# Gated cross-attention with an expert layer on 8 cores: each unit's row of maxima is copied by VectorE instead of ScalarE

## The chip, the cores and the metric

One Trainium2 chip, 8 cores, one launch. Each core takes 128 of the 1024 tokens (one half of one of four batches) with the whole context of its batch; the cores don't talk to each other. The metric is the device time in microseconds of the slowest core.

## What is computed

The reference, cut to what matters here:

```python
q = (xn @ Wq).reshape(b, n, 16, 64).transpose(0, 2, 1, 3) * 64 ** -0.5
kv = cn @ Wkv                        # one head of keys and values for all 16 heads of queries
k, v = kv[..., :64], kv[..., 64:]
attn = softmax(einsum('bhid,bjd->bhij', q, k), axis=-1)      # 512 context rows j
out = einsum('bhij,bjd->bhid', attn, v).reshape(b, n, 1024) @ Wo
out = out + silu(gate) * h @ Wff2    # h, gate = xn @ Wff1
x = x + tanh(g_xattn) * out
x = x + tanh(g_ffn) * (routed experts, 4 of 8, and a shared one)
```

`xn` and `cn` are layer norms of the tokens and of the context. Everything is fp32 at its interface.

## The kernel before, in words

Five engines run programs of their own, written out by hand and held together by semaphores: TensorE (PE), VectorE (DVE), ScalarE (ACT), GpSimd (POOL) and the DMA queue of SyncE (SP). Each engine takes its program in the written order, so where an operation stands in it also says what it is behind.

The 16 heads are worked in 8 units of two heads, and each unit in two chunks of 256 context rows (chunk n = 2u or 2u + 1). The queries are split into a high fp16 part and the rest, also fp16 (`qa`, `qb`), and the keys alike (`ka`, `kb`). Queries are projected in three batches: units 0 and 1, units 2 to 4, units 5 to 7. For each batch ACT writes the highs (`query_highs`, L479 to L485) and DVE the lows (`query_lows`, L651 to L660).

For the softmax the kernel subtracts each query's maximum over the context before the exponential, and it does that within the matmul. For unit u:

- PE, `row_scores(u)` (L263 to L270, operations recorded at L239): scores with queries in the partitions, 128x1024, into the two banks of `bM`. It waits until DVE has read the unit before out of them.
- DVE, `maxima(u)` (L662 to L665): the maxima of the two heads, `mx`.
- PE, `rows_of_maxima(u)` (L272 to L280, recorded at L239 as ident,mx): two small matmuls that turn the two columns into one row of 256 in PSUM, `bC`. They wait for the row of the unit before to be copied (`crow_ready`).
- the copy, `row_of_maxima(u)` (L487 to L490): that row, 1x256, fp32 in PSUM, to fp16 in row 64 of `qb`, against which row 64 of `kb` holds -1. It raises `crow_ready`.
- PE, `scores(n)` (L282 to L306): scores with the context in the partitions, first `ka` by `qa` (L293), then `kb` by `qb` (L304), which takes the maxima off in the same sum. Ahead of L304 of a unit's first chunk PE waits for `crow_ready`.
- ACT, `exponentiate(n)` (L496 to L504): two exponentials of the bank, one to fp32 (L501), one to fp16 (L503). POOL subtracts one from the other for the low part (L229); for chunk 13 DVE does.
- PE, `outputs(u)` (L308 to L345, products at L339, L341 and L343): probabilities by values into PSUM; DVE, `normalise(u)` (L667 to L674): reciprocal of the sums and product; PE transposes (L355), ACT copies to `oT` (L494).

PE's loop (L407 to L425) runs for each u: scores(2u+1), rows_of_maxima(u+1), row_scores(u+2), scores(2u+2), transpose_output(u-2), outputs(u-1). In u = 0 feed_forward(0) stands behind scores(1) and feed_forward(1) behind scores(2); their gates are ACT's L509 and DVE's `gate` (L676 to L681, with L679 first). Ahead of the loop stand row_scores(0), the projections of batches 1 and 2, rows_of_maxima(0), row_scores(1) and scores(0).

ACT's program around the change: highs of batch 1, row_of_maxima(0), highs of batch 2, and then for each u exponentiate(2u), row_of_maxima(u+1), exponentiate(2u+1), oT(u-2), with the gates' tanh in u = 0 and 1.

DVE's: maxima(0), values' lows (L688), lows of batch 1, maxima(1), lows of batch 2, and then for each u maxima(u+2), a gate in u = 0 and 1, normalise(u-1). In u = 6, where no maxima are left, two small operations on the values (L698, L699) stand in their place and the low part of chunk 13 follows.

SP issues the loads, the copy of the high queries to `qb` for batches 1 and 2 by DMA (L199), and the store.

Of the kernel before, what the change touches and what calls it, by code (L numbers as in the profile page):

```python
# [5 lines left out]
P = 128  # L6
# [4 lines left out]
ACT = mybir.ActivationFunctionType  # L11
# [6 lines left out]
def flamingo_gated_moe(nc, x, ctx_in, par, wq_d, wf1_d, wof2_d, wgus_d, wd_d, wds_d, out, dims):  # L18

    J, H, DH, FF, E, I = dims["J"], dims["H"], dims["DH"], dims["FF"], dims["E"], dims["I"]  # L20
# [7 lines left out]
    UNITS = H // 2  # L28
# [3 lines left out]
    OW = DH + 1  # L32
# [17 lines left out]
    with ExitStack() as stack:  # L50
        def sb(name, shape, dt=F32):
            return stack.enter_context(nc.sbuf_tensor(name, shape, dt))

        def sem(name):
            return stack.enter_context(nc.semaphore(name))
# [7 lines left out]
        bC, bX = bank[6], bank[7]  # L63
# [39 lines left out]
        qb = sb("qb", [OW, H, P], F16)  # L103
# [26 lines left out]
        sg, us, h = sb("sg", [P, E, I]), sb("us", [P, EP, I]), sb("h", [P, E, I])  # L130
# [24 lines left out]
        crow_done, crow_ready = sem("crow_done"), sem("crow_ready")  # L155
# [319 lines left out]
        def _(act):  # L475
# [3 lines left out]
            def query_highs(i):  # L479
                a, b = QBATCH[i]  # L480
                act.wait_ge(q_done, i + 1)
                o = bQ[i][:, 0:(b - a) * P].rearrange("p (u q) -> p u q", q=P)
                for h in range(2):
                    last = nc.scalar.activation(qa[0:DH, 2 * a + h:2 * b:2, :], o[h * DH:(h + 1) * DH, :, :], ACT.Copy)  # L484
                last.then_inc(qh_ready, 1)  # L485

            def row_of_maxima(u):  # L487
                act.wait_ge(crow_done, u + 1)
                nc.scalar.activation(qb[DH:OW, 2 * u:2 * u + 2, :], bC[0:1, 0:2 * P].rearrange("p (h q) -> p h q", h=2),  # L489
                                     ACT.Copy).then_inc(crow_ready, 1)  # L490

            def output_transposed(u):
                act.wait_ge(t_done, u + 1)
                nc.scalar.activation(oT[:, u, :], (bC if u == UNITS - 1 else bX)[:, 0:P], ACT.Copy).then_inc(oT_ready, 1)  # L494

            def exponentiate(n):  # L496

                act.wait_ge(s_done, n + 1)
                if n >= PSLOTS:
                    act.wait_ge(o_done, (n - PSLOTS) // 2 + 1)  # L500
                last = nc.scalar.activation(p32[:, n % PSLOTS, :], bank_of(n), ACT.Exp, scale=SM_SCALE)  # L501
                if n < SPLIT:
                    last = nc.scalar.activation(ph[:, n % PSLOTS, :], bank_of(n), ACT.Exp, scale=SM_SCALE)  # L503
                last.then_inc(p_done, 1)  # L504

            def gates_tanh(half):

                act.wait_ge(f_done, half + 1)
                nc.scalar.activation(th[:, half, :, :], b_f[half][:, 0:2 * P].rearrange("p (i q) -> p i q", i=2), ACT.Tanh,  # L509
                                     scale=0.5).then_inc(th_ready, 1)  # L510
# [13 lines left out]
            for t in range(CT):  # L524
# [14 lines left out]
            nc.scalar.activation(vm[:, :, 0:DH], b_v[:, 0:JT * DH].rearrange("p (t d) -> p t d", d=DH),  # L539
                                 ACT.Copy).then_inc(vh_ready, 1)  # L540
            query_highs(1)
            row_of_maxima(0)
            query_highs(2)
            for u in range(UNITS):
                exponentiate(2 * u)
                if u == 0:
                    gates_tanh(0)
                if u + 1 < UNITS:
                    row_of_maxima(u + 1)
                if u == 1:  # L550
                    gates_tanh(1)
                exponentiate(2 * u + 1)
                if u >= 2:
                    output_transposed(u - 2)
# [30 lines left out]
        def _(dve):  # L585
            done = [0]

            def step(ins):

                done[0] += 1  # L590
                ins.then_inc(chain, 1)
                dve.wait_ge(chain, done[0])
# [58 lines left out]
            def query_lows(i):  # L651
                a, b = QBATCH[i]
                dve.wait_ge(qh_ready, i + 1)
                o = bQ[i][:, 0:(b - a) * P].rearrange("p (u q) -> p u q", q=P)
                for h in range(2):
                    hs = slice(2 * a + h, 2 * b, 2)
                    last = nc.vector.tensor_tensor(qa[DH:P, hs, :], o[h * DH:(h + 1) * DH, :, :], qa[0:DH, hs, :], ALU.subtract)  # L657
                last.then_inc(ql_ready, 1)
                if i == 0:
                    nc.vector.tensor_copy(qb[0:DH, 2 * a:2 * b, :], qa[0:DH, 2 * a:2 * b, :]).then_inc(qb_ready, 1)  # L660

            def maxima(u):  # L662
                hs = slice(2 * u, 2 * u + 2)
                dve.wait_ge(m_done, u + 1)
                nc.vector.tensor_reduce(mx[:, hs], bM, AX_X, ALU.max).then_inc(mx_ready, 1)  # L665

            def normalise(u):  # L667
                dve.wait_ge(o_done, u + 1)
                if u >= 2:
                    dve.wait_ge(t_done, u - 1)  # L670
                o = b_o[u][:, 0:2 * OW].rearrange("p (h w) -> p h w", w=OW)
                step(nc.vector.reciprocal(rden[:, u % 2, :], o[:, :, DH]))
                nc.vector.tensor_tensor(on[:, u % 2, :, :], o[:, :, 0:DH],
                                        rden[:, u % 2, :].unsqueeze(2).broadcast_to([P, 2, DH]), ALU.mult).then_inc(on_ready, 1)  # L674

            def gate(half):  # L676
                dve.wait_ge(th_ready, half + 1)
                g, h = (b_f[half][:, i * 2 * P:(i + 1) * 2 * P].rearrange("p (i q) -> p i q", i=2) for i in range(2))
                step(nc.vector.scalar_tensor_tensor(ag[:, half, :, :], th[:, half, :, :], 1.0, g, ALU.add, ALU.mult))  # L679
                nc.vector.scalar_tensor_tensor(ffT[:, 2 * half:2 * half + 2, :], h, 0.5, ag[:, half, :, :], ALU.mult,  # L680
                                               ALU.mult).then_inc(ff_ready, 1)  # L681
# [5 lines left out]
            dve.wait_ge(vh_ready, 1)  # L687
            nc.vector.tensor_tensor(vm[:, :, OW:VW], b_v[:, 0:JT * DH].rearrange("p (t d) -> p t d", d=DH), vm[:, :, 0:DH],  # L688
                                    ALU.subtract).then_inc(vl_ready, 1)
            query_lows(1)  # L690
            maxima(1)
            query_lows(2)
            for u in range(UNITS):
                if u + 2 < UNITS:
                    maxima(u + 2)
                elif u + 2 == UNITS:

                    nc.vector.memset(v32[:, :, DH:OW], 1.0).then_inc(v32_ready, 1)  # L698
                    nc.vector.tensor_tensor(v32[:, :, 0:DH], vm[:, CT:JT, 0:DH], vm[:, CT:JT, OW:VW], ALU.add).then_inc(v32_ready, 1)  # L699
                for n in (2 * u, 2 * u + 1):  # L700
                    if n in DVE_LOWS:
                        dve.wait_ge(p_done, n + 1)
                        dve.wait_ge(o_done, (n - PSLOTS) // 2 + 1)
                        nc.vector.tensor_tensor(pl[:, n % PSLOTS, :], p32[:, n % PSLOTS, :], ph[:, n % PSLOTS, :],
                                                ALU.subtract).then_inc(pl_dve, 1)
                if u < 2:
                    gate(u)
                if u >= 1:
                    normalise(u - 1)
            normalise(UNITS - 1)  # L710


# [115 lines left out]
```

## Time and profile before

| | us |
|---|---|
| three runs, median (lowest to highest) | 55.29 (53.34 to 55.48) |
| the profiled execution | 53.68 |
| its span, slowest core | 51.9 |
| spans of the cores 0 to 7 | 51.9, 50.9, 51.3, 51.1, 50.8, 51.9, 51.9, 50.3 |
| busy on core 5: PE, ACT, DVE, POOL | 44.2, 36.9, 30.7, 18.4 |

The span runs from the first to the last instruction of a core; what the execution takes more, 1.8 us, lies around it. Times of rows are from the start of the span of core 5, one of the three slowest. A group of matmuls with x2 is shown with the end of its last, which is modelled; where the length of such a row overlaps the start of the next, the distance from start to start tells what a matmul cost.

### The profile page before, as it was taken

Reading aid. Unit: us, or ns where it says so; the run is one execution under the profiler, and the core shown is the slowest. Engines: PE = TensorE matmul, PEld = TensorE weight load, DVE = VectorE, ACT = ScalarE, POOL = GpSimd, SP = SyncE. Lnnn points to the kernel's source line nnn. Section 1 sums busy time; section 2 is a strip of 40 time slices with the busy share of each in tenths; the row PEclk is TensorE's granted clock in tenths of the full one; section 3 lists DMA queues with packets and bytes.
Section 4 is the critical chain, followed back from the end, with each engine's and each line's share of the span. In section 5 each row is a group of like instructions: output and inputs, shape, how many; then the busy total and the mean of one; then the engine's idle time right before and its main releaser. Section 6 shows DMA issues by size and latency. Waiting matters only on the chain.

```text
span 51.9 us, 1158 instructions; the slowest of 8 cores (50.3 to 51.9 us)
## 1 busy us (share of the span) xinstructions
PE 44.1 (85%) x417; PEld 29.6 (57%) x417; DVE 30.2 (58%) x86; ACT 37.0 (71%) x83; POOL 18.5 (36%) x29
## 2 busy tenths in 40 slices
PE   3999750798898999989999999999999789958910
PEld 0333130796677677647484858899997174406700
DVE  3109940059999998996474748635231645887220
ACT  0743870199999999999999999998862299936000
POOL 4700000000000859698979797944400000050000
PEclk9999999999999999999999999999999999999999
DMA  0499397999622300000000000000000000000001
GB/s 0 126 234 120 107 330 226 322 339 327 232 86 60 76 0 0 13 0 0 0 0 0 19 0 6 0 0 13 0 0 0 0 0 0 0 0 0 0 0 51
DMA packets 1685, 3.49 MB, mean 67 GB/s; under 512 B 208, under 2 KB 1040, under 8 KB 1680
## 3 DMA queue, kind: packets, MB, share of 16 engines
q1 hardware_dynamic: 1392, 3.25, 22.1%
q10 hardware_dynamic: 288, 0.17, 1.1%
q8 instruction: 3, 0.05, 0.4%
q14 instruction: 2, 0.02, 0.1%
HBM read 3.16 MB, written 0.07 MB: 62 GB/s over the span
## 4 chain that ended last, share of the span: by engine, by line
PE 45%; ACT 21%; DMA 15%; DVE 8%; issue 4%; SPq 2%; DVEq 0%
PE ps L239 19%; DMA wq<-in_wq 15%; PE ps L304 6%; ACT p L501 5%; ACT ph L503 5%; PE ps L293 5%; PE ps L341 3%; PE ps L339 3%; PE ps L343 3%; ACT L569 2%; DVE mx L665 2%; ACT qb L489 2%; PE ps L355 2%; PE ps L336 2%; DVE qa L657 2%
## 5 line engine op out<-in xcount | busy, mean ns | idle before, releaser
L229 POOL TENSOR_TENSOR pl<-p,ph 128x512 f16<-128x512 f32 x14 | 16.1, 1158 | 18.3 <-ACT ph L503 18.3
L665 DVE TENSOR_REDUCE mx<-ps 128x2 f16<-128x1024 f32 x8 | 9.8, 1222 | 2.3 <-PE ps L239 2.3
L501 ACT ACTIVATE p<-ps 128x512 f32<-128x512 f32 x16 | 9.7, 607 | 0.2
L239 PE MATMUL ps<-warm 128*16 128x512 f16 x28 | 8.4, 457 | 0.9 <-POOL warm L208 0.9
L503 ACT ACTIVATE ph<-ps 128x512 f16<-128x512 f32 x15 | 9.1, 608 | 0.0
L341 PE MATMUL ps<-vm,ph 128*128 128x64 f16 x60 | 6.4, 195 | 0.0
L304 PE MATMUL ps<-qb,kb 65*128 65x256 f16 x32 | 6.1, 272 | 0.3 <-ACT qb L489 0.2
L339 PE MATMUL ps<-vm,ph 128*128 128x65 f16 x60 | 6.3, 193 | 0.0
L343 PE MATMUL ps<-vm,pl 128*128 128x65 f16 x60 | 6.3, 192 | 0.0
L293 PE MATMUL ps<-qa,ka 128*128 128x256 f16 x32 | 6.1, 272 | 0.0
L239 PEld LDWEIGHTS ps<-warm 128*16 128x16 f16 x28 | 2.7, 103 | 5.6 <-issue 2.9
L339 PEld LDWEIGHTS ps<-vm,ph 128*128 128x128 f16 x60 | 5.7, 97 | 0.2
L341 PEld LDWEIGHTS ps<-vm,ph 128*128 128x128 f16 x60 | 5.6, 97 | 0.1
L343 PEld LDWEIGHTS ps<-vm,pl 128*128 128x128 f16 x60 | 5.6, 99 | 0.0
L657 DVE TENSOR_TENSOR qa<-ps,qa 64x384 f16<-64x384 f32 (+1 forms) x6 | 3.1, 511 | 3.2 <-ACT qa L484 3.1
L239 PE MATMUL ps<-ka,qa 128*128 128x512 f16 x16 | 4.8, 383 | 0.1
L484 ACT ACTIVATE qa<-ps 64x384 f16<-64x384 f32 (+1 forms) x6 | 2.7, 448 | 2.7 <-PE ps L239 2.6
L239 PE MATMUL ps<-xnT,wq 128*128 128x128 f32 x16 | 2.2, 281 | 2.3 <-DMA wq<-in_wq 2.3
L234 POOL TENSOR_TENSOR h<-sg,us 128x256 f32<-128x256 f32 x1 | 0.8, 767 | 8.5 <-ACT sg L573 8.5
L304 PEld LDWEIGHTS ps<-qb,kb 65*128 65x128 f16 x32 | 2.7, 97 | 1.7 <-issue 1.3
L293 PEld LDWEIGHTS ps<-qa,ka 128*128 128x128 f16 x32 | 2.7, 97 | 1.7
L239 PEld LDWEIGHTS ps<-xnT,wq 128*128 128x128 f32 x16 | 2.0, 191 | 2.6 <-DMA wq<-in_wq 2.5
(118 smaller groups left out, 75.2 us busy)
## 6 DMA issues: line engine op xcount, KB each, us to landing
wof<-in_wof SPq DMA_DIRECT2D x1, 768.0 KB, 10.8
wgus<-in_wgus SPq DMA_DIRECT2D x1, 580.0 KB, 11.7
wq<-in_wq SPq DMA_DIRECT2D x1, 512.0 KB, 7.7
wf<-in_wf SPq DMA_DIRECT2D x1, 512.0 KB, 8.6
cs<-in_ctx SPq DMA_DIRECT2D x2, 128.0 KB, 3.0
wd<-in_wd SPq DMA_DIRECT2D x1, 256.0 KB, 10.8
qb<-qa SPq DMA_DIRECT2D x2, 96.0 KB, 2.0
pars<-in_par ACTq DMA_DIRECT2D x1, 103.0 KB, 3.2
```

What stands on the lines that cost most here:

```text
L229: nc.gpsimd.tensor_tensor(pl[:, n % PSLOTS, :], p32[:, n % PSLOTS, :], ph[:, n % PSLOTS, :], ALU.subtract).then_inc(pl_ready, 1)
L239: return nc.tensor.matmul(o, l, r, start=start, stop=stop)
L293: nc.tensor.matmul(o[:, i * 2 * P:(i + 1) * 2 * P], ka[:, k0:k0 + P], qa[:, hs, :], start=(i == 0), stop=False, skip_group_check=True)
L304: last = nc.tensor.matmul(o[:, i * 2 * P:(i + 1) * 2 * P], kb[:, k0:k0 + P], qb[:, hs, :], start=False, stop=True, skip_group_check=True)
L339: nc.tensor.matmul(o[:, ones], ph[:, n % PSLOTS, c0:c0 + P], vm[:, t, 0:OW], start=first, stop=False, skip_group_check=True)
L341: nc.tensor.matmul(o[:, h * OW:h * OW + DH], ph[:, n % PSLOTS, c0:c0 + P], vm[:, t, OW:VW], start=False, stop=False, skip_group_check=True)
L343: last = nc.tensor.matmul(o[:, ones], pl[:, n % PSLOTS, c0:c0 + P], vm[:, t, 0:OW], start=False, stop=end, skip_group_check=True)
L484: last = nc.scalar.activation(qa[0:DH, 2 * a + h:2 * b:2, :], o[h * DH:(h + 1) * DH, :, :], ACT.Copy)
L501: last = nc.scalar.activation(p32[:, n % PSLOTS, :], bank_of(n), ACT.Exp, scale=SM_SCALE)
L503: last = nc.scalar.activation(ph[:, n % PSLOTS, :], bank_of(n), ACT.Exp, scale=SM_SCALE)
L657: last = nc.vector.tensor_tensor(qa[DH:P, hs, :], o[h * DH:(h + 1) * DH, :, :], qa[0:DH, hs, :], ALU.subtract)
L665: nc.vector.tensor_reduce(mx[:, hs], bM, AX_X, ALU.max).then_inc(mx_ready, 1)
```

## The change

The function `row_of_maxima` leaves ACT's program and is written for DVE, with the same operands, the same wait and the same semaphore. Its calls leave the two places in ACT's program. On DVE, row_of_maxima(0) stands behind the values' lows and ahead of the lows of batch 1; row_of_maxima(u+1) stands first in iteration u of the loop, directly ahead of maxima(u+2), and in u = 6 ahead of the memset of L698. Nothing else is changed.

```diff
--- before.py
+++ after.py
@@ -484,11 +484,6 @@
                     last = nc.scalar.activation(qa[0:DH, 2 * a + h:2 * b:2, :], o[h * DH:(h + 1) * DH, :, :], ACT.Copy)
                 last.then_inc(qh_ready, 1)
 
-            def row_of_maxima(u):
-                act.wait_ge(crow_done, u + 1)
-                nc.scalar.activation(qb[DH:OW, 2 * u:2 * u + 2, :], bC[0:1, 0:2 * P].rearrange("p (h q) -> p h q", h=2),
-                                     ACT.Copy).then_inc(crow_ready, 1)
-
             def output_transposed(u):
                 act.wait_ge(t_done, u + 1)
                 nc.scalar.activation(oT[:, u, :], (bC if u == UNITS - 1 else bX)[:, 0:P], ACT.Copy).then_inc(oT_ready, 1)
@@ -539,14 +534,11 @@
             nc.scalar.activation(vm[:, :, 0:DH], b_v[:, 0:JT * DH].rearrange("p (t d) -> p t d", d=DH),
                                  ACT.Copy).then_inc(vh_ready, 1)
             query_highs(1)
-            row_of_maxima(0)
             query_highs(2)
             for u in range(UNITS):
                 exponentiate(2 * u)
                 if u == 0:
                     gates_tanh(0)
-                if u + 1 < UNITS:
-                    row_of_maxima(u + 1)
                 if u == 1:
                     gates_tanh(1)
                 exponentiate(2 * u + 1)
@@ -664,6 +656,11 @@
                 dve.wait_ge(m_done, u + 1)
                 nc.vector.tensor_reduce(mx[:, hs], bM, AX_X, ALU.max).then_inc(mx_ready, 1)
 
+            def row_of_maxima(u):
+                dve.wait_ge(crow_done, u + 1)
+                nc.vector.tensor_copy(qb[DH:OW, 2 * u:2 * u + 2, :],
+                                      bC[0:1, 0:2 * P].rearrange("p (h q) -> p h q", h=2)).then_inc(crow_ready, 1)
+
             def normalise(u):
                 dve.wait_ge(o_done, u + 1)
                 if u >= 2:
@@ -687,10 +684,13 @@
             dve.wait_ge(vh_ready, 1)
             nc.vector.tensor_tensor(vm[:, :, OW:VW], b_v[:, 0:JT * DH].rearrange("p (t d) -> p t d", d=DH), vm[:, :, 0:DH],
                                     ALU.subtract).then_inc(vl_ready, 1)
+            row_of_maxima(0)
             query_lows(1)
             maxima(1)
             query_lows(2)
             for u in range(UNITS):
+                if u + 1 < UNITS:
+                    row_of_maxima(u + 1)
                 if u + 2 < UNITS:
                     maxima(u + 2)
                 elif u + 2 == UNITS:
```

## Rows read from the trace of the kernel before

**Rows 1.** The page of the slowest core: busy time, granted clock, chain's shares, ACT's costliest line.
```profile
PE 44.2 (85%) x417; PEld 29.7 (57%) x417; DVE 30.7 (59%) x86; ACT 36.9 (71%) x83; POOL 18.4 (36%) x29
...
PEclk9999999999999999999999999999999999999999
...
PE 45%; ACT 17%; DMA 15%; DVE 11%; issue 6%; SPq 2%; DVEq 0%
...
L501 ACT ACTIVATE p<-ps 128x512 f32<-128x512 f32 x16 | 9.7, 609 | 0.2
```

**Rows 2.** The chain that ended last, in order: start us, length us, what.
```profile
22.21 0.38 ACT qb L489
```

**Rows 3.** PE in order of time: start, length, engine, line, output<-inputs, idle before.
```profile
13.86 0.27 PE L239 MATMUL ps<-ident,mx 128*1 128x128 f16 x2
...
16.61 0.27 PE L239 MATMUL ps<-ident,mx 128*1 128x128 f16 x2 [0.16 <-DVE mx L665]
...
17.26 0.38 PE L293 MATMUL ps<-qa,ka 128*128 128x256 f16 x2
17.48 0.38 PE L304 MATMUL ps<-qb,kb 65*128 65x256 f16 x2
...
19.99 0.38 PE L304 MATMUL ps<-qb,kb 65*128 65x256 f16 x2
...
22.13 0.38 PE L293 MATMUL ps<-qa,ka 128*128 128x256 f16 x2
...
22.73 0.38 PE L304 MATMUL ps<-qb,kb 65*128 65x256 f16 x2 [0.22 <-ACT qb L489]
...
23.76 0.19 PE L343 MATMUL ps<-vm,pl 128*128 128x65 f16 x1
...
24.32 0.27 PE L239 MATMUL ps<-ident,mx 128*1 128x128 f16 x2
...
24.97 0.38 PE L293 MATMUL ps<-qa,ka 128*128 128x256 f16 x2
...
25.38 0.38 PE L304 MATMUL ps<-qb,kb 65*128 65x256 f16 x2
...
30.69 0.38 PE L304 MATMUL ps<-qb,kb 65*128 65x256 f16 x2
```

**Rows 4.** DVE in order of time, same columns.
```profile
14.17 1.13 DVE L657 TENSOR_TENSOR qa<-ps,qa 64x384 f16<-64x384 f32 x2
15.33 1.23 DVE L665 TENSOR_REDUCE mx<-ps 128x2 f16<-128x1024 f32 x1
16.59 1.12 DVE L657 TENSOR_TENSOR qa<-ps,qa 64x384 f16<-64x384 f32 x2
17.74 1.23 DVE L665 TENSOR_REDUCE mx<-ps 128x2 f16<-128x1024 f32 x1
...
19.97 1.22 DVE L665 TENSOR_REDUCE mx<-ps 128x2 f16<-128x1024 f32 x1 [0.22 <-PE ps L239]
21.11 0.41 DVE L679 SCALAR_TENSOR_TENSOR ag<-th,ps 128x256 f32<-128x256 f32 x1
...
21.89 0.16 DVE L672 RECIPROCAL rden<-ps 128x2 f32<-128x2 f32 x1
...
22.33 1.22 DVE L665 TENSOR_REDUCE mx<-ps 128x2 f16<-128x1024 f32 x1
23.99 0.17 DVE L672 RECIPROCAL rden<-ps 128x2 f32<-128x2 f32 x1 [0.44 <-PE ps L343]
```

**Rows 5.** DVE by line and shape: count, busy us, mean ns of one, idle before.
```profile
L648 DVE TENSOR_SCALAR cnT<-ps,pars 128x256 f32<-128x256 f32 x1 | 0.5, 544 | 0.8 <-PE ps L260 0.8
...
L688 DVE TENSOR_TENSOR vm<-ps,vm 128x256 f16<-128x256 f32 x1 | 0.4, 406 | 0.0
...
L660 DVE COPY qb<-qa 64x512 f16<-64x512 f16 x1 | 0.3, 285 | 0.0
```

**Rows 6.** POOL in order of time, one unit's two subtractions.
```profile
26.42 2.30 POOL L229 TENSOR_TENSOR pl<-p,ph 128x512 f16<-128x512 f32 x2 [0.35 <-ACT ph L503]
```

## The prediction

> **What bounds the kernel now.** First the page of the slowest core [rows 1]: TensorE (PE) is busy 85% of the span, ScalarE (ACT) 71%, VectorE (DVE) 59%, and in the chain that ended last PE holds 45%, ACT 17%, DVE 11%. The shares are averages over stages, so the stage of the change is read for itself, about 13.9 to 34 us from the span's start. There ACT hardly idles (0.2 us ahead of all sixteen L501 exponentials, same rows), and the chain runs through ACT's copy of the row of maxima and from it into the kb,qb products of L304 [rows 2, 3]. So far ACT looks like the bound.
>
> Second, PE in order of time [rows 3]. PE stands still for that copy only where a gap shows between L293 and L304 of one chunk. Undisturbed they are 0.22 us apart (17.26, 17.48). Chunk 6: 22.13, then 22.73, a stall of 22.73 - 22.35 = 0.38. Chunk 8: 24.97, then 25.38, a stall of 0.19. The next two units repeat it: from 25.38 to 30.69 is 5.31, or 2.65 each, like 22.73 to 25.38; without the stall a unit is 2.65 - 0.19 = 2.46. So four waits are in reach, 0.38 + 3 x 0.19 = 0.96 us; the units before and after don't wait for it (17.48 and 19.99 follow without a gap). PE is the second bound, right beneath ACT.
>
> Third, DVE in order of time [rows 4]. In the steady units it has room: it idles 0.44 us ahead of the reciprocal at 23.99. Early it has none: from 14.17 to about 19.7 the lows of batch 1, maxima(1), the lows of batch 2, maxima(2) and the gates follow each other without a gap, and PE's rows_of_maxima(1) at 16.61 waits for maxima(1), which ends 15.33 + 1.23 = 16.56; semaphore to start is 0.05.
>
> **The change part by part.** Removed from ACT: 8 copies of 0.38 us [rows 2], 3.0 us. ACT isn't then on the path of the steady units: 2.65 - 0.40 (0.38 and a gap) = 2.25 against PE's 2.46. What is late next there is PE itself. POOL follows with 2.30 for its two subtractions per unit [rows 6], under 2.46, so it doesn't become the bound either.
>
> Added to DVE: 8 copies of 1x256, fp32 in PSUM to fp16. The trace of before has no such copy on DVE. The nearest row is 128x256 fp16 from fp32 PSUM, a tensor_tensor of 406 ns [rows 5]; on another number of partitions with the same length I take the same time. From above: 544 ns, the L648 tensor_scalar of that length out of PSUM. From below: 285 ns, DVE's COPY of 512 fp16 elements between SBUF tiles. I take 0.41 us, and 0.44 us as the distance to the next start, since it has the type, the source and the length.
>
> The Trainium skill (VectorE: DVE Perf Modes, "Mode 2×_2P — use both read ports for one tensor") says that the double-rate mode of fp32 copies needs SBUF at both ends, as PSUM has one read port. Rows 5 alone would also allow the quick COPY's 285 ns; by it the forecast below would gain 0.37 us less delay, by the rule it stays.
>
> The order on DVE decides the rest, because DVE takes its program in order. Here is each copy's place.
>
> Copy(0) stands ahead of the lows of batch 1. rows_of_maxima(0) ends 13.86 + 0.27 = 14.13 [rows 3], so it starts 14.17, where the lows start now, and ends 14.58. Scores(0) wants it at about 14.7 as now: no loss on PE. But the DVE chain behind it moves by 0.44: lows of batch 1 at 14.61, maxima(1) at 15.77, lows of batch 2 at 17.03. PE's rows_of_maxima(1) moves from 16.61 to 17.05.
>
> Copy(1) is the costly one. It stands ahead of maxima(2), but that is behind the lows of batch 2. PE has delivered the row at 17.32; DVE begins the lows at 17.03 and reaches the copy only where maxima(2) stood, 17.74 + 0.44 = 18.18. It ends 18.59, and L304 of chunk 2, in order on PE, runs at 18.64 in place of 17.48: **1.16 us late**. Behind it in PE's queue wait feed_forward(1), scores(3), rows_of_maxima(2) and row_scores(3); ACT's exponentials have nothing to do meanwhile. SP's and POOL's queues aren't passed: no DMA moves.
>
> Copy(2): maxima(2) runs from 18.62, the gate behind it takes 1.14 from maxima to gate and 0.78 for the gate (19.97, 21.11, 21.89 in rows 4), so DVE is free at 20.54. rows_of_maxima(2) comes at about 20.28 to 20.55. Copy(2) runs 20.60 to 21.01, and chunk 4's L304 wants it at 19.99 + 1.16 = 21.15. Hidden, with 0.09 to spare.
>
> Copy(3): maxima(3) starts when row_scores(3) is through, 19.97 + 1.16 = 21.13; then gate(1) at 22.27, normalise(0) at 23.05, and the copy 0.44 later (21.89 to 22.33 in rows 4) at 23.49, ending 23.90. Chunk 6 wants it at 22.35 + 1.16 = 23.51 and gets it at 23.95. Against 22.73 that is **1.22 us late**.
>
> Copies (4) to (7): from the last product of an outputs stage (23.76, L343) the reciprocal starts 0.23 later (23.99), normalise ends at 0.72, rows_of_maxima starts at 0.56 (24.32) and ends at 0.83. The copy runs 0.87 to 1.28, ready at 1.33. L304 wants it at 24.97 + 0.22 - 23.76 = 1.43. Hidden with 0.10 to spare, in the time that DVE idles for row_scores. So the three waits of units 3 to 5 go, 3 x 0.19 = 0.58 with rounding (5.31 + 2.65 against 3 x 2.46). From 30.69 on PE runs without such waits now, and will.
>
> Sum: +1.22 - 0.58 = +0.64 us. The profiled execution took 53.68 us (span 51.9 and 1.8 around it): 54.32, +1.2%. That execution lies 1.6 us under the median of the three runs, 55.29; by that measure it is 55.29 + 0.64 = **55.93 us**, which I give. Two per cent, about what a measurement of this kernel can tell from no change, is 1.1 us.
>
> Size of the error: the copy's length enters three times up to 23.95 (copies 0, 1, 3). With 285 ns it is 3 x 0.12 = 0.37 less: +0.27. With 544 ns it is 3 x 0.13 = 0.40 more, and a steady copy is ready at 0.87 + 0.54 + 0.05 = 1.46 against 1.43, so each of four units loses 0.03: 0.64 + 0.40 + 0.12 = about +1.15. PE will idle in two pieces of some 0.6 us, ahead of 17.05 and of 18.64; the granted clock stayed at full speed through all slices with PE at 85% [rows 1], and I price no loss of clock for so short pieces, which is an assumption.
>
> **The rivals.** The costless copy, on the other side: ACT is the bound (for it: the chain of rows 2 and ACT's 0.2 us of idleness), DVE's copies lie in its gaps, all four PE waits go and nothing replaces them: 53.68 - 0.96 = 52.72, or 54.33 on the median, -1.8%. The place that decides is L304 of chunk 2: this rival needs copy(1) by 17.48. Against it: rows 4 show DVE in the lows of batch 2 then. Only if an operation could overtake another would it come. The Trainium skill (PSUM — Partial Sum Buffer, "Engine vs sequencer instructions") says that VectorE's queue is strictly first in, first out; by it this rival falls, and the starts of rows 4 stand in program order throughout.
>
> The long copy: the copy takes 0.54 us or more, a start out of PSUM on a single partition not being cheaper than on 128. Every steady unit then waits too, DVE's path through normalise, copy and maxima sits beside PE's, and the sum is +1.15 or more: 54.8 here, 56.4 on the median, past 2%. For it: the 544 ns row; against: that row has two per-partition scalars and fp32 output, the 406 ns row has the copy's own types.
>
> The quick copy: 285 ns, +0.27: 53.95, or 55.56.
>
> No net effect: ACT's earlier finish of the exponentials lets later units catch up completely. Against: PE's queue has no gap but those counted, so nothing else can be regained: 53.7, or 55.3.
>
> **How the numbers follow.** Forecast (two PE stalls, three waits won back, +0.4 to +1.0): 0.58. Long copy: 0.17. Quick copy: 0.11. No net effect: 0.07. The faster rival: 0.07. Slower by over 2%: most of the long copy (0.13), and 0.07 of the forecast, in all 0.20. Faster by over 2%: 1.1 us is more than the 0.96 within reach, so 0.04. Within 2%: 0.76. The range must take in the executions' own spread, 53.34 to 55.48 before: low 53.6 (the lowest run with the quick copy's +0.27), high 56.5 (the median with the long copy).
>
> **What the profile of after would show.** L304 of chunk 2 some 0.9 us after L293 of the same chunk, waiting for DVE's copy; the copy between the lows of batch 2 and maxima(2) with no idleness ahead of it; a second wait ahead of chunk 6, after normalise(0); then units of 2.46; ACT idle in each. I am wrong if chunk 2's L304 doesn't wait, if the copy is far from 0.41, or if the units stay at 2.65 for another reason, POOL or the exponentials.

## The result, and the profile after

The four runs of the changed kernel have a median of 54.17 us, those of the kernel before, now also four, 54.31 us. Each median has some slower executions in it, on a lower granted clock, and each in its own share; the comparison that counts leaves these out: **ratio 1.0164, 95% interval 1.0114 to 1.0214**, slower by 0.6 to 1.1 us of some 53.3. The interval ends just above 2%, so a slowdown of 2% isn't excluded. The profiled execution took 54.03 us against 53.68. What I forecast of the change itself is +0.64 us.

Its slowest core is 7 (52.3 us); I read core 5 in both, so that the rows stand beside those ahead of the prediction. Core 5 starts its attention 1.34 us earlier here (L304 of chunk 0 at 13.39 against 14.73), and the eight cores of one execution differ by as much in their spans; rows are therefore compared by their distance from that instruction. The page of core 5, section 1, the shares of the chain, and its rows of the two groups that changed most:

```profile
PE 43.9 (85%) x417; PEld 29.6 (58%) x417; DVE 34.2 (67%) x94; ACT 34.5 (67%) x75; POOL 18.4 (36%) x29
...
PE 47%; DVE 27%; DMA 8%; issue 6%; ACT 6%; SPq 1%; DVEq 0%
...
L496 ACT ACTIVATE p<-ps 128x512 f32<-128x512 f32 x16 | 9.5, 595 | 1.4 <-PE ps L304 1.2
...
L304 PE MATMUL ps<-qb,kb 65*128 65x256 f16 x32 | 6.1, 271 | 1.1 <-DVE qb L661 1.1
```

Against [rows 1] ACT fell from 36.9 to 34.5 us busy, DVE rose from 30.7 to 34.2, and the chain that ended last went from 17% ACT and 11% DVE to 6% and 27%. ACT now idles 1.4 us ahead of its exponentials, not 0.2; PE idles 1.1 us ahead of L304, for DVE.

PE in order of time, after, with the columns of [rows 3]: L304 of chunk 0, rows_of_maxima(1), L304 of chunk 2, then L293 and L304 of chunks 4, 6 and 8, and L304 of 10, 12 and 14.

```profile
13.39 0.38 PE L304 MATMUL ps<-qb,kb 65*128 65x256 f16 x2
...
15.59 0.27 PE L239 MATMUL ps<-ident,mx 128*1 128x128 f16 x2 [0.49 <-DVE mx L657]
...
17.29 0.38 PE L304 MATMUL ps<-qb,kb 65*128 65x256 f16 x2 [0.67 <-DVE qb L661]
...
19.57 0.38 PE L293 MATMUL ps<-qa,ka 128*128 128x256 f16 x2
...
19.80 0.38 PE L304 MATMUL ps<-qb,kb 65*128 65x256 f16 x2
...
21.93 0.38 PE L293 MATMUL ps<-qa,ka 128*128 128x256 f16 x2
...
22.78 0.38 PE L304 MATMUL ps<-qb,kb 65*128 65x256 f16 x2 [0.46 <-DVE qb L661]
...
25.02 0.38 PE L293 MATMUL ps<-qa,ka 128*128 128x256 f16 x2
...
25.25 0.38 PE L304 MATMUL ps<-qb,kb 65*128 65x256 f16 x2
...
27.71 0.38 PE L304 MATMUL ps<-qb,kb 65*128 65x256 f16 x2
...
30.25 0.38 PE L304 MATMUL ps<-qb,kb 65*128 65x256 f16 x2
...
33.05 0.39 PE L304 MATMUL ps<-qb,kb 65*128 65x256 f16 x2
```

Three rows more of before, PE on core 5: L304 of chunk 0, L293 of chunk 12, L304 of chunk 14.

```profile
14.73 0.38 PE L304 MATMUL ps<-qb,kb 65*128 65x256 f16 x2
...
30.37 0.38 PE L293 MATMUL ps<-qa,ka 128*128 128x256 f16 x2
...
33.48 0.38 PE L304 MATMUL ps<-qb,kb 65*128 65x256 f16 x2
```

Chunk 2's L304 stands 17.29 - 13.39 = 3.90 behind chunk 0's, before 17.48 - 14.73 = 2.75: 1.15 late. Chunk 6's stands at 9.39 against 8.00: 1.39 late. Chunk 14's stands at 19.66 against 18.75: **0.91 late**. That is the whole effect; 0.87 us is what the ratio makes of 53.3. It isn't one core's accident: chunk 14's distance is 18.74 to 18.76 on the eight cores before and 19.59 to 19.67 after. And behind chunk 14 the two cores take the same: 51.4 - 33.05 = 18.35, 51.9 - 33.48 = 18.42.

DVE in order of time, after, same columns as [rows 4]. CAST is the copy (now L661), L649 the lows, L657 the maxima.

```profile
12.83 0.42 DVE L661 CAST qb<-ps 1x256 f16<-1x256 f32 x1
...
13.17 1.11 DVE L649 TENSOR_TENSOR qa<-ps,qa 64x384 f16<-64x384 f32 x2
...
15.57 1.12 DVE L649 TENSOR_TENSOR qa<-ps,qa 64x384 f16<-64x384 f32 x2
...
16.72 0.42 DVE L661 CAST qb<-ps 1x256 f16<-1x256 f32 x1
...
21.70 0.16 DVE L669 RECIPROCAL rden<-ps 128x2 f32<-128x2 f32 x1
...
22.22 0.42 DVE L661 CAST qb<-ps 1x256 f16<-1x256 f32 x1
...
24.68 0.42 DVE L661 CAST qb<-ps 1x256 f16<-1x256 f32 x1
```

The copy at 16.72 is the step that costs. rows_of_maxima(1) had begun 15.59 and was through at 15.86, the lows of batch 2 ran from 15.57, and the copy came behind them without idleness. PE got the row at 17.29.

ACT idled 1.20 us ahead of the exponential of chunk 2, which starts at 17.70 behind that L304.

### The profile page after: what moved, and what is told of

Same layout as the page of the kernel before. It is cut to its first block, busy times and chain, and to the rows that moved or that the text cites. A ratio compares the mean times of both kernels' runs of the same rounds, so it can differ in the third digit from the quotient of the medians.

```text
span 52.3 us, 1158 instructions; the slowest of 8 cores (51.3 to 52.3 us)
## 1 busy us (share of the span) xinstructions
PE 44.5 (85%) x417; PEld 29.7 (57%) x417; DVE 33.7 (65%) x94; ACT 34.5 (66%) x75; POOL 18.4 (35%) x29
## 4 chain that ended last, share of the span: by engine, by line
PE 46%; DVE 21%; DMA 14%; ACT 8%; issue 5%; SPq 2%; DVEq 0%
PE ps L239 21%; DMA wq<-in_wq 14%; DVE mx L657 7%; DVE qa L649 6%; PE ps L304 6%; PE ps L293 4%; PE ps L341 3%; PE ps L339 3%; PE ps L343 3%; ACT L561 2%; DVE qb L661 2%; PE ps L355 2%; PE ps L336 2%; SPq L188 2%; PE ps L456 1%
## 5 line engine op out<-in xcount | busy, mean ns | idle before, releaser
L239 PE MATMUL ps<-warm 128*16 128x512 f16 x28 | 9.4, 501 | 0.9 <-POOL warm L208 0.9
L657 DVE TENSOR_REDUCE mx<-ps 128x2 f16<-128x1024 f32 x8 | 9.8, 1223 | 0.6
L304 PE MATMUL ps<-qb,kb 65*128 65x256 f16 x32 | 6.1, 271 | 1.1 <-DVE qb L661 1.1
L293 PE MATMUL ps<-qa,ka 128*128 128x256 f16 x32 | 6.1, 272 | 0.0
L649 DVE TENSOR_TENSOR qa<-ps,qa 64x384 f16<-64x384 f32 (+1 forms) x6 | 3.1, 509 | 2.1 <-ACT qa L484 2.0
L489 ACT ACTIVATE oT<-ps 128x128 f32<-128x128 f32 x8 | 2.2, 276 | 3.1 <-PE ps L355 3.1
L304 PEld LDWEIGHTS ps<-qb,kb 65*128 65x128 f16 x32 | 2.7, 97 | 2.3 <-issue 1.6
L661 DVE CAST qb<-ps 1x256 f16<-1x256 f32 x8 | 3.3, 416 | 0.7
L293 PEld LDWEIGHTS ps<-qa,ka 128*128 128x128 f16 x32 | 2.7, 98 | 1.7
```

The costliest lines, as they stand in the source:

```text
L239: return nc.tensor.matmul(o, l, r, start=start, stop=stop)
L293: nc.tensor.matmul(o[:, i * 2 * P:(i + 1) * 2 * P], ka[:, k0:k0 + P], qa[:, hs, :], start=(i == 0), stop=False, skip_group_check=True)
L304: last = nc.tensor.matmul(o[:, i * 2 * P:(i + 1) * 2 * P], kb[:, k0:k0 + P], qb[:, hs, :], start=False, stop=True, skip_group_check=True)
L661: nc.vector.tensor_copy(qb[DH:OW, 2 * u:2 * u + 2, :], bC[0:1, 0:2 * P].rearrange("p (h q) -> p h q", h=2)).then_inc(crow_ready, 1)
```

## The experiments

The theory: DVE takes its operations in program order and has no slack from the values' lows to maxima(2), and little up to normalise(0); what a copy costs is set by what stands ahead of it there. PE's queue carries each delay on. Rivals: each copy costs its own length and way to PE wherever it stands; or ACT was the bound, and its freed time is worth more or less than PE's waits. The distance of chunk 14's L304 from chunk 0's is read in each trace; it was 18.75 before and 19.66 after.

### One copy back at a time: e1, e2, e3

The kernels are the changed one, with `row_of_maxima` defined for ACT too and some copies issued by ACT where they were before, DVE skipping them: copy 0 in e1, copy 1 in e2, both in e3. For e2:

```diff
 # e2, ACT's loop
+                if u + 1 in (1,):
+                    row_of_maxima(u + 1)
 # e2, DVE's loop
-                if u + 1 < UNITS:
+                if u + 1 < UNITS and u + 1 not in (1,):
                     row_of_maxima(u + 1)
```

> Only copy(0) goes back to ScalarE; copies 1 to 7 stay on VectorE. Order theory (VectorE takes its program in order, its chain from 14.2 to 18.6 us has no slack): copy(0) pushed that chain by 0.34 (13.17 - 12.83 in the trace of after), so L304 of chunk 2 runs 0.34 earlier than after, 0.82 late against before instead of 1.16, and so does chunk 6; total against before 0.92 - 0.34 = +0.58 us, ratio 1.011. Rival, the cost is the copy's way from VectorE to TensorE alone (0.14 us and 0.42 per copy, wherever it stands): one copy fewer of eight, about 0.1 less, +0.8 us, ratio 1.015.

PE on core 2, L304 of chunks 0 and 14:

```profile
14.63 0.39 PE L304 MATMUL ps<-qb,kb 65*128 65x256 f16 x2
...
33.96 0.38 PE L304 MATMUL ps<-qb,kb 65*128 65x256 f16 x2
```

Ratio 1.0125 (1.0072 to 1.0178). Chunk 14 stands at 33.96 - 14.63 = 19.33, +0.58 against before, as expected; on the other cores it is 19.25 to 19.34, so that the hundredths are luck. The interval alone would also let the rival's 1.015 stand; the distance, +0.5 to +0.6 on every core, doesn't reach the rival's +0.8.

> Only copy(1) goes back to ScalarE. Order theory: L304 of chunk 2 is late by 0.34 only (the push of copy(0)), not 1.16; then copy(2), behind gate(0) on VectorE, takes over: chunk 4's L304 0.63 late, chunk 6's about 0.78 late; the three later units give back 0.49; total +0.29 us, ratio 1.005. Rival (cost per copy): +0.8 us, ratio 1.015.

Ratio 1.0070 (1.0033 to 1.0107): the rival's 1.015 is out. PE on core 6, L304 of chunks 0 and 2, L293 and L304 of chunk 4, L304 of chunk 14:

```profile
14.47 0.38 PE L304 MATMUL ps<-qb,kb 65*128 65x256 f16 x2
...
17.54 0.38 PE L304 MATMUL ps<-qb,kb 65*128 65x256 f16 x2
...
19.83 0.38 PE L293 MATMUL ps<-qa,ka 128*128 128x256 f16 x2
...
20.41 0.38 PE L304 MATMUL ps<-qb,kb 65*128 65x256 f16 x2 [0.20 <-DVE qb L668]
...
33.48 0.39 PE L304 MATMUL ps<-qb,kb 65*128 65x256 f16 x2
```

Chunk 2's L304 stands at 17.54 - 14.47 = 3.07, 0.32 late and not 1.15: that is copy(0)'s push, the rest of the wait is gone. It comes back in part at chunk 4, 20.41 - 19.83 - 0.22 = 0.36, where copy(2) stands behind gate(0): that L304 is 5.94 behind chunk 0's against 5.26 before, 0.68 late where 0.63 was expected. Total 33.48 - 14.47 = 19.01, +0.26.

> Copies 0 and 1 go back to ScalarE. Order theory: no delay at chunk 2; copy(2) stands behind gate(0) until 19.72 in the clock of before and makes chunk 4's L304 0.29 late; copy(3) behind gate(1) and normalise(0) makes chunk 6's 0.44 late; 0.49 comes back: total -0.05 us, ratio 0.999. Rival (cost per copy): two of eight copies fewer, +0.7 us, ratio 1.013.

PE on core 0, L304 of chunks 0 and 14:

```profile
14.65 0.39 PE L304 MATMUL ps<-qb,kb 65*128 65x256 f16 x2
...
33.34 0.38 PE L304 MATMUL ps<-qb,kb 65*128 65x256 f16 x2
```

Ratio 1.0007 (0.9968 to 1.0045), chunk 14 at 33.34 - 14.65 = 18.69, -0.06. The two early copies make the whole difference between the change and no change.

### The other end: only the steady copies on DVE (e4)

The edit is the one above with the four copies 0 to 3 on ACT.

> Copies 0 to 3 go back to ScalarE, 4 to 7 stay on VectorE, where it idles between normalise and the next maxima. Order theory: as before up to chunk 6 (L304 at the same distance from chunk 0), then units of 2.46, 2.46 and 2.54 instead of 2.65: total -0.49 us, ratio 0.991. Rival (ScalarE's freed time is worth nothing and each VectorE copy costs): ratio 1.00 or above.

Ratio **0.9927 (0.9892 to 0.9962)**, the lowest of the kernels here that compute the whole, and faster than both kernels of the change. PE, L304 of chunks 0, 6, 8 and 14 on core 5:

```profile
14.22 0.38 PE L304 MATMUL ps<-qb,kb 65*128 65x256 f16 x2
...
22.21 0.38 PE L304 MATMUL ps<-qb,kb 65*128 65x256 f16 x2 [0.20 <-ACT qb L489]
...
24.68 0.38 PE L304 MATMUL ps<-qb,kb 65*128 65x256 f16 x2
...
32.40 0.39 PE L304 MATMUL ps<-qb,kb 65*128 65x256 f16 x2
```

Chunk 6 stands at 7.99, where it did before (8.00); the wait for ACT's copy(3) is still there. From there a unit is 2.47 (24.68 - 22.21), not 2.65. Chunk 14 stands at 18.18, -0.57 where -0.49 was expected.

### The copy ahead of the lows (e5)

```diff
             maxima(1)
+            row_of_maxima(1)
             query_lows(2)
             for u in range(UNITS):
-                if u + 1 < UNITS:
+                if u >= 1 and u + 1 < UNITS:
                     row_of_maxima(u + 1)
```

This tells "behind the lows" from "no slack in the chain".

> All copies on VectorE, but copy(1) stands ahead of the lows of batch 2. Order theory with a chain without slack: copy(1) now waits 0.3 us for rows_of_maxima(1) and L304 of chunk 2 is late by 0.34 only; the lows of batch 2, maxima(2), gate(0) and copy(2) behind it move by the idle time too, rows_of_maxima(2) waits for maxima(2), chunk 4's L304 is 1.41 late and chunk 6's 1.55; 0.49 comes back: +1.06 us, ratio 1.020, no better than the change itself (1.016). Rival, the place alone is at fault (the copy behind the lows): the delay is 0.34 at chunk 2 and 0.5 to 0.6 at chunk 6, total about +0.1 us, ratio 1.002.

The timed executions of this run, of e6b, and of the first runs of e7 and e9 gave no ratio; their traces are read on cores with a granted clock of 0.99 to 1.00. PE on core 7, L304 of chunks 0 and 2, rows_of_maxima(2), L304 of chunks 4 and 14; then DVE's copy(1) there:

```profile
13.83 0.38 PE L304 MATMUL ps<-qb,kb 65*128 65x256 f16 x2
...
16.90 0.38 PE L304 MATMUL ps<-qb,kb 65*128 65x256 f16 x2
...
19.11 0.27 PE L239 MATMUL ps<-ident,mx 128*1 128x128 f16 x2 [0.49 <-DVE mx L657]
...
20.43 0.38 PE L304 MATMUL ps<-qb,kb 65*128 65x256 f16 x2 [0.30 <-DVE qb L661]
...
33.60 0.38 PE L304 MATMUL ps<-qb,kb 65*128 65x256 f16 x2
```

```profile
16.34 0.42 DVE L661 CAST qb<-ps 1x256 f16<-1x256 f32 x1 [0.36 <-PE ps L239]
```

Chunk 2 is only 16.90 - 13.83 - 2.75 = 0.32 late. But DVE idled 0.36 for its row, everything behind moved, PE's rows_of_maxima(2) waited 0.49 for maxima(2), and chunk 4's L304 waited for copy(2). Chunk 14 stands at 19.77, +1.02.

> The kernel with copy(1) ahead of the lows of batch 2 again, on another chip, for its ratio: the trace has L304 of chunk 14 at 1.02 us over before. Saturated chain: ratio 1.019 (1.02 / 53.3), not better than the change. Place alone: 1.002.

Ratio 1.0167 (1.0114 to 1.0220). Moving the copy removes the wait that one sees and gives nothing: the chain is what is full.

### How well the steady copies are covered (e6b)

```diff
                 dve.wait_ge(crow_done, u + 1)
+                if u >= 4:
+                    nc.vector.tensor_copy(spare[DH:OW, 2 * u:2 * u + 2, :],
+                                          bC[0:1, 0:2 * P].rearrange("p (h q) -> p h q", h=2))
                 nc.vector.tensor_copy(qb[DH:OW, 2 * u:2 * u + 2, :],
```

> VectorE copies the rows of units 4 to 7 twice, first into a tile that nobody reads, then into its place. It measures the cover of the steady copies. Copy and way to TensorE end 1.38 after the last product of the outputs stage and are wanted at 1.43; a second copy adds 0.34. Order theory: chunks 8, 10 and 12 stall 0.25 to 0.35 each, chunk 14 does not (three products of the feed-forward stand there instead of row_scores), total 0.92 + 0.9 = +1.8 us, ratio 1.034. Rival, VectorE has room in the steady units (it idles 0.15 to 0.44 in each): the second copy is hidden, ratio 1.016.

PE on core 4, L304 of chunk 0, L294 (the former L293) and L305 of chunk 8, then of chunk 14:

```profile
13.81 0.38 PE L305 MATMUL ps<-qb,kb 65*128 65x256 f16 x2
...
25.44 0.38 PE L294 MATMUL ps<-qa,ka 128*128 128x256 f16 x2
...
26.00 0.38 PE L305 MATMUL ps<-qb,kb 65*128 65x256 f16 x2 [0.17 <-DVE qb L665]
...
34.25 0.38 PE L294 MATMUL ps<-qa,ka 128*128 128x256 f16 x2
...
34.48 0.38 PE L305 MATMUL ps<-qb,kb 65*128 65x256 f16 x2
```

The second copy costs 26.00 - 25.44 - 0.22 = 0.34 in chunk 8, just what it takes on DVE from start to start, so the single copy has no cover left. Chunk 14, where the feed-forward products stand in between, has none of it (0.23). The total is 34.48 - 13.81 = 20.67, +1.92. In the trace of after the same can be seen: copy(4) ends 24.68 + 0.42 = 25.10, and L304 runs at 25.25 where 25.02 + 0.22 = 25.24 was wanted. The steady copies are hidden to the hundredth of a microsecond, not by the 0.10 that I had worked out.

### No copy at all (e7)

```diff
+            nc.vector.memset(qb[DH:OW, :, :], 0.0).then_inc(crow_ready, UNITS)
-            row_of_maxima(0)
-                if u + 1 < UNITS:
-                    row_of_maxima(u + 1)
```

> No copy of the row of maxima at all: the row of qb is set to 0 once at the start, so the maxima are not taken off; TensorE still forms the rows, and never waits for a copy. It is the costless copy. If the copies' whole worth is TensorE's waits: 0.38 at chunk 6 and 0.49 in the three units behind it go, -0.87 us, ratio 0.984. Rival, ScalarE was the bound: 8 x 0.4 us on its chain, of which up to 3 us would come back, ratio 0.95 to 0.97.

PE on core 0, L304 of chunks 0, 6 and 14:

```profile
14.96 0.38 PE L304 MATMUL ps<-qb,kb 65*128 65x256 f16 x2
...
22.58 0.39 PE L304 MATMUL ps<-qb,kb 65*128 65x256 f16 x2
...
32.77 0.39 PE L304 MATMUL ps<-qb,kb 65*128 65x256 f16 x2
```

Chunk 6 stands at 7.62, 0.38 less than before, the wait counted there; chunk 14 at 17.81, -0.94.

> The kernel without any copy of the row again, on another chip, for its ratio: the trace has L304 of chunk 14 at 0.94 us under before, so 0.982 if all that the copies cost lies in TensorE's waits up to there; 0.95 to 0.97 if ScalarE was the bound.

Ratio 0.9807 (0.9759 to 0.9856), 1.0 us. Here is the floor of the costless copy, priced at -0.96 in the prediction: with no copy on any engine PE's own queue takes all that is left. ACT was a bound only by those four waits.

### Copy(3) between gate(1) and normalise(0) (e9, e10)

```diff
                 if u < 2:
                     gate(u)
+                if u == 1:
+                    row_of_maxima(3)
                 if u >= 1:
                     normalise(u - 1)
```

with copies 0 to 2 on ACT and 4 to 7 on DVE as in e4.

> Copies 0 to 2 on ScalarE, copy(3) on VectorE between gate(1) and normalise(0), copies 4 to 7 on VectorE as in the change. Order theory: up to chunk 5 as before; copy(3) starts 21.93 in the clock of before, ends 22.35 and lets L304 of chunk 6 run at 22.49 instead of 22.73: -0.24, and -0.49 in the units behind: -0.73 us, ratio 0.986. Rival, maxima(4) moved by the copy makes rows_of_maxima(4) wait and takes it back: ratio 0.991, like the kernel with copies 0 to 3 on ScalarE.

PE on core 0, L304 of chunks 0 and 6 and the transpose (L355) behind it; then DVE's second operation of normalise(0):

```profile
13.99 0.39 PE L304 MATMUL ps<-qb,kb 65*128 65x256 f16 x2
...
21.83 0.38 PE L304 MATMUL ps<-qb,kb 65*128 65x256 f16 x2
...
22.27 0.33 PE L355 MATMUL ps<-ident,on 128*128 128x128 f32 x1
...
32.41 0.38 PE L304 MATMUL ps<-qb,kb 65*128 65x256 f16 x2
```

```profile
21.92 0.29 DVE L678 TENSOR_TENSOR on<-ps,rden 128x128 f32<-128x128 f32 x1
```

Chunk 6 gained: 21.83 - 13.99 = 7.84 against 8.00. But normalise(0) moved behind the copy, ended at 21.92 + 0.29 = 22.21, and transpose_output(0), which stands right behind chunk 6 in PE's queue and had not waited before (22.94, right behind 22.73), came 22.27 - 21.83 = 0.44 after L304 instead of 0.21. The rival's loss of 0.24 has about the size of this wait, 0.23, but not its place: it named rows_of_maxima(4), it was the transpose. Chunk 14 stands at 32.41 - 13.99 = 18.42, -0.33 and not -0.73. Of the 0.40 that are missing, 0.08 are at chunk 6 itself (the expectation puts it at 22.49 - 14.73 = 7.76), 0.23 are the transpose's wait, and 0.09 aren't accounted for.

> Copies 0 to 2 on ScalarE, copy(3) between gate(1) and normalise(0), 4 to 7 on VectorE, again, on another chip, for its ratio: the trace has L304 of chunk 14 at 0.33 us under before where 0.73 was expected: ratio 0.994 by the trace, 0.986 by the first expectation.

Ratio 0.9945 (0.9909 to 0.9982), as the trace says (0.33 of 53.3 us less, 0.994), not 0.986. I then moved the transpose:

```diff
-                    if u >= 2:
+                    if u >= 3:
                         transpose_output(u - 2)
                 if u >= 1:
                     outputs(u - 1)
+                if u == 2:
+                    transpose_output(u - 2)
```

> Copies 0 to 2 on ScalarE, copy(3) on VectorE between gate(1) and normalise(0), 4 to 7 on VectorE, and TensorE's transpose_output(0) moved behind outputs(1). If the trace of the same kernel without the last step was read rightly (its transpose waited 0.22 us for normalise(0), which copy(3) had pushed), that wait goes: L304 of chunk 14 comes 0.6 us earlier than before (by the distance from chunk 0's), ratio 0.988. Rival, the exponentials behind the later oT(0) copy, or maxima(4), take its place: ratio 0.994 as without the step.

Ratio 0.9954 (0.9907 to 1.0002). The expected 0.988 is outside, and no gain over e9's 0.9945 shows. Which of the two rivals took it can't be read, as this kernel's one profiled execution ran far off its others (103.8 us; the median of the twelve is 53.14). That stays open.

### All together

Distance of chunk 14's L304 from chunk 0's, its difference to before, that over 53.3 us, and the measured ratio:

| kernel | distance | difference | by the trace | measured |
|---|---|---|---|---|
| before | 18.75 | | | |
| the change | 19.66 | +0.91 | 1.017 | 1.0164 |
| e1, copy 0 on ACT | 19.33 | +0.58 | 1.011 | 1.0125 |
| e2, copy 1 on ACT | 19.01 | +0.26 | 1.005 | 1.0070 |
| e3, copies 0, 1 on ACT | 18.69 | -0.06 | 0.999 | 1.0007 |
| e4, copies 0 to 3 on ACT | 18.18 | -0.57 | 0.989 | 0.9927 |
| e5, copy 1 ahead of the lows | 19.77 | +1.02 | 1.019 | 1.0167 |
| e6b, copies 4 to 7 twice | 20.67 | +1.92 | 1.036 | none |
| e7, no copy | 17.81 | -0.94 | 0.982 | 0.9807 |
| e9, copy 3 in the middle | 18.42 | -0.33 | 0.994 | 0.9945 |
| e10, the transpose moved as well | none | | | 0.9954 |

The ratios of e5, e7 and e9 are those of their second runs. Where there are both, the value by the trace lies in the interval of the ratio, e4's (0.9893) at its very edge. One distance on PE carries the time of the whole kernel. Another core of the same trace at full clock mostly lies within 0.1 of the table, with one piece of 0.08 in the unit from chunk 10 to 12 or without it (e4's core 1 has 18.31, e7's core 4 17.99), so the hundredths of a single core say little.

## Why the prediction was right, and where its terms were off

The direction, the mechanism and the place held: two PE stalls, at chunk 2 behind the lows and at chunk 6 behind gate(1) and normalise(0), and later units that give part back. The size was +0.64 where 0.91 is in the trace and about 0.87 in the ratio: 0.17 of the difference are at chunk 6, 0.09 in what the later units give back. By its steps:

- The copy's length, 0.41: measured 0.416, all eight alike. The double-rate mode that the Trainium skill excludes for a PSUM source (VectorE: DVE Perf Modes, "Mode 2×_2P — use both read ports for one tensor") did not come, and the trace agrees with that rule: 0.416, against the quick COPY's 0.285.
- Copy(0) pushes the chain by 0.44: it was 0.34 (12.83 to 13.17), since the next operation starts before the copy's end. Taken too high by 0.10.
- From DVE to PE 0.05: it was 17.29 - 17.14 = 0.15. The mis-sized term that mattered. I had taken it from maxima to rows_of_maxima (16.56 to 16.61 in [rows 3, 4]) though the chain's row of ACT's copy, 22.21 + 0.38 = 22.59 to 22.73, already showed 0.14 for the way from a copy to L304.
- Chunk 2, 1.16 late: 1.15. It is right by luck, because those two errors cancel: the place and the wait were right, two of the terms were not.
- Copy(2) hidden: yes, 19.57 to 19.80.
- Chunk 6, 1.22 late: 1.39. Of the 0.17, 0.09 are the way to PE (22.64 to 22.78), 0.08 the copy's later start behind normalise(0): from its reciprocal to the copy it is 0.52 (21.70 to 22.22), not the 0.44 that I took from the step to the maxima.
- Copies 4 to 7 hidden with 0.10 to spare: hidden, with 0.01. Again the 0.10 of the way. e6b showed it.
- The later units (the prediction calls them 3 to 5; chunks 8, 10 and 12 belong to units 4 to 6) give back 0.58: on core 5 0.49 (7.96 before, 30.25 - 22.78 = 7.47 after). I had let the wait of 0.19 repeat three times from the unit's length; in the third unit it was 30.69 - 30.37 - 0.22 = 0.10, and 0.08 of that unit is something else, which is there still (30.25 - 27.71 = 2.54). On cores 2 and 6 of the same trace that piece is missing, the unit takes 2.46 to 2.47 and the three give back 0.57. What the piece is stays open; the term was right but for it.
- ACT not the bound, POOL neither: right; e7 shows the first. No loss of clock from PE's idle pieces: right, core 5's granted clock was 1.000 with 0.49 idle ahead of 15.59 and 0.67 ahead of 17.29.
- The costless copy at -0.96: 1.0 us in e7. The in-order queue that stood against it, by the starts of DVE's rows, held (the Trainium skill, PSUM — Partial Sum Buffer, "Engine vs sequencer instructions"): no copy of the eight came ahead of its place.
- The absolute 55.93: it rests on the median of three runs, which a fourth moved by 1.0 us. The median after is 54.17, 1.76 below it and inside the stated range only because that was wide enough for the executions' own spread. The executions that the ratio compares lie at about 53.3 before and at 54.03 to 54.29 after; +0.64 on the first is 53.9.

## What to carry to other kernels

Here offloading an engine that looks full helped only by the waits that its consumer showed, and the receiving engine's program decided the price. So for each moved operation ask what stands ahead of it there at that moment, one unit at a time, as the start of a pipeline is full where its steady part has room. A mixed assignment (here copies 0 to 3 on ACT, 4 to 7 on DVE) can beat either pure one. Take the way from one engine to another from the same pair of instructions, not from the nearest semaphore.

## What was not expected of the hardware

The way from the end of a copy to L304 on PE is 0.14 to 0.15 us for both ACT and DVE, and from the end of maxima to rows_of_maxima only 0.05 us, though both are a semaphore between two engines. The recorded ends don't explain it: that of the maxima lies 0.08 behind the start of the next operation on DVE (19.97 + 1.22 = 21.19 against 21.11 in [rows 4]), and that of the copy as much (12.83 + 0.42 = 13.25 against 13.17). The cause stays open.

In the profiled execution of e10 L304 followed L293 by 0.44 us instead of 0.22 on core 0, the distance of half the rate, while the granted clock of that core is given as 1.000, the level of 2.4 GHz:

```profile
17.80 0.61 PE L293 MATMUL ps<-qa,ka 128*128 128x256 f16 x2
...
18.25 0.61 PE L304 MATMUL ps<-qb,kb 65*128 65x256 f16 x2
```

VectorE and ScalarE kept their usual pace on that core (maxima 1.23 us, exponentials 0.60). What held PE at half its rate there is not told by the clock column, and no run of this study looked for it.
